# Two self attentions rewritten: dense float32 queries against masked keys, and scores laid out by query, in a two-block transformer kernel

**Profile.** The page is one execution under the profiler, slowest core; times in us unless marked ns, Lnnn a source line. Parts: engine busy times, 40 slices in busy tenths (PEclk is TensorE's granted clock), DMA queues, the critical chain, the costliest instruction groups (busy, mean ns, idle before and its releaser), DMA issues.

```text
span 102.4 us, 1960 instructions; the slowest of 8 cores (101.4 to 102.4 us)
## 1 busy us (share of the span) xinstructions
PE 90.3 (88%) x705; PEld 73.7 (72%) x705; DVE 52.1 (51%) x144; ACT 54.7 (53%) x125; POOL 24.1 (23%) x44
## 2 busy tenths in 40 slices
PE   4989999999979998789798999999999997589590
PEld 3765677657738667449595899889989995389390
DVE  5371899993045781047407788841201324992351
ACT  0806859877942636739594265562263314738050
POOL 6099600896002500004304010000000003150300
PEclk9999999999999999999999999999999999999999
DMA  1799999998000000000000000000000000000000
GB/s 23 202 273 413 314 317 298 342 331 252 13 0 0 0 0 0 6 0 0 0 0 0 6 0 0 0 0 0 6 0 0 0 0 0 0 0 6 0 0 26
DMA packets 2856, 7.24 MB, mean 71 GB/s; under 512 B 448, under 2 KB 2208, under 8 KB 2464
## 3 DMA queue, kind: packets, MB, share of 16 engines
q1 hardware_dynamic: 1888, 6.64, 20.0%
q10 hardware_dynamic: 960, 0.49, 2.1%
HBM read 7.06 MB, written 0.07 MB: 70 GB/s over the span
## 4 chain that ended last, share of the span: by engine, by line
PE 63%; DVE 17%; ACT 6%; POOL 4%; issue 4%; DMA 3%; DVEq 0%; ACTq 0%; POOLq 0%
PE bank L320 8%; PE bank L609 7%; POOL rstd L936 4%; PE bank L402 4%; PE bank L574 4%; DMA x<-x_in 3%; PE bank L553 3%; PE bank L389 2%; ACT probs L720 2%; DVE mxc L880 2%; PE bank L345 2%; PE bank L648 2%; DVE z L839 2%; PE bank L539 2%; PE bank L544 2%
## 5 line engine op out<-in xcount | busy, mean ns | idle before, releaser
L936 POOL TENSOR_TENSOR rstd<-ve,minus_half 128x1 f32<-128x1 f32 x10 | 5.5, 552 | 53.2 <-DVE ve L836 53.0
L695 ACT ACTIVATE probs<-bank 128x512 f32<-128x512 f32 x24 | 13.2, 602 | 6.7 <-PE bank L600 4.9
L822 DVE RECIPROCAL rden<-bank 128x8 f32<-128x8 f32 (+2 forms) x10 | 2.1, 206 | 21.4 <-PE bank L609 11.3
L851 DVE TENSOR_REDUCE mx<-bank 128x2 fp32r<-128x512 f32 x16 | 10.0, 684 | 0.2 <-PE bank L368 0.2
L539 PE MATMUL bank<-blank 128*128 128x256 f32 x42 | 8.6, 322 | 0.0
L609 PEld LDWEIGHTS bank<-v,probs 128*128 128x128 f32 x64 | 7.6, 192 | 0.2
L609 PE MATMUL bank<-v,probs 128*128 128x65 f32 x64 | 7.6, 272 | 0.0
L832 DVE BATCH_NORM_STATS2 stats<-bank 128x6 f32<-128x128 f32 x8 | 2.4, 295 | 10.3 <-PE bank L553 4.1
L539 PEld LDWEIGHTS bank<-blank 128*128 128x128 f32 x42 | 6.5, 207 | 0.5 <-issue 0.2
L661 ACT ACT_TABLE_LOAD x4 | 5.1, 1283 | 2.8 <-issue 2.8
L944 POOL TENSOR_TENSOR xb<-x,rows 128x128 f32<-128x128 f32 x9 | 4.1, 459 | 8.2 <-DVE x L868 8.1
(11 more groups left out here) (160 smaller groups left out, 215.9 us busy)
## 6 DMA issues: line engine op xcount, KB each, us to landing
wd<-wd_in SPq DMA_DIRECT2D x1, 1792.0 KB, 20.6
kv<-kv_in SPq DMA_DIRECT2D x1, 1536.0 KB, 10.9
wc<-wc_in SPq DMA_DIRECT2D x1, 1536.0 KB, 15.9
wb<-wb_in SPq DMA_DIRECT2D x1, 704.0 KB, 6.7
wa<-wa_in ACTq DMA_DIRECT2D x3, 128.0 KB, 5.3
rows<-rows_in SPq DMA_DIRECT2D x1, 384.0 KB, 5.2
x<-x_in SPq DMA_DIRECT2D x1, 128.0 KB, 3.5
wa<-wa_in SPq DMA_DIRECT2D x1, 128.0 KB, 4.1
```

Of the source, the lines that this page charges most:

```text
L695: act.activation(probs[:, slot_of[(*step, k)], :], ps[:], ACT.Exp, scale=SCALE0 if ph == "sa0" else SCALE1).then_inc(done, 1)
L851: dve.tensor_reduce(mx0[:, :, n, 32 * (2 * half + g) + 3 * HD0], ps[:].rearrange("p (q k) -> p q k", q=QT), AX_X, ALU.max, negate=True).th ...
L936: pool.tensor_tensor(rstd[:, i:i + 1], ve[:, i:i + 1], minus_half[:], ALU.pow).then_inc(rstd_set, 1)
```

**Old kernel.**

- two timed runs: 103.79 and 111.51 us (median 107.65)
- profiled execution: 104.15 us, span of its slowest core 102.4 us
- spans of the eight cores: 101.4 to 102.4 us, granted TensorE clock 1.00 on all
- PE busy: 90.3 us, 88% of the span, 705 matmuls
- VectorE, ScalarE, GpSimd busy: 52.1, 54.7, 24.1 us
- chain of work that ended last: PE 63%, VectorE 17%, ScalarE 6%, GpSimd 4%
- DMA: 7.24 MB, in the first 27 us

**Task.**

```python
# block 0: 16 heads of 8, x is 256 x 128
h = layernorm(x, ln1_g, ln1_b)
q, k, v = h @ wq.T + bq, h @ wk.T + bk, h @ wv.T + bv      # heads of 8
p = softmax(q_h @ k_h.T * 8 ** -0.5)                       # 256 x 256 a head
x = x + concat(p @ v_h) @ wo.T + bo
...                                                        # cross attention, MLP with gelu
# block 1: 16 heads of 64
h = layernorm(x, g1, b1)
p = softmax((h @ Wq_h) @ (h @ Wk_h).T * 64 ** -0.5)        # own 128 queries x 256 keys a head
x = concat(p @ (h @ Wv_h)) @ Wo1 + bo1 + x
...                                                        # cross attention, GEGLU
```

**Modification.** In `sa0` the query and key weights are packed densely by ScalarE, so one projection each (`q0`, `k0`) replaces four. GpSimd makes four masked copies of the keys (`kp`, float32, and `kph`, fp32r); `b0` reads `qh` and `kph`, and the scores by key (`c0`) are float32 matmuls of `kp` and `qf` into four banks, to which `e0` adds the negated maxima by fp32r matmuls that use the broadcast maxima as weights and the identity as the moving side. The biases are gathered by a small matmul (`bd`). In `sa1` full scores are made once, by query (`r1`, three fp32r matmuls a head); VectorE takes the maximum, ScalarE the exponential with the row sum, GpSimd (VectorE for pairs 6 and 7) divides, PE turns the probabilities (`x1`), VectorE copies them, and `pv1` has the values as weights and the probabilities as the moving side, two heads in column halves. The ring has eight banks until the first use of the sums. Several `pre` steps move in the order. The diff, cut to its core:

```diff
 ACT_ROWS = (0,)
+NP = 4
+DVE_NORMED = (6, 7,)
+ACT_TURNED = ()
...
-sa0: ln ln nm nm T pre: hot sa0: T pre: hot hot sa0: k0 q0 kr q0 k0 b0 b0 kr q0 k0 q0 kr pre: hot sa0: v0 m0 b0 v0 c0
-b0 pre: hot sa0: c0 b0 k0 pre: ck0 sa0: m0 b0 kr pre: hot sa0: c0 b0 c0 pv0 m0 b0 c0 pv0 m0 o0 c0 c0 c0 pre: cv1 sa0:
-pv0 pv0 o0 o0 o0 oT ca0: ln ln sa0: oT wo0 ca0: nm sa0: wo0 pre: ck1 ca0: up nm T pre: hot ca0: T up q0c q0c n0 n0
-pre: qk ca0: x0 s0 a0 x0 pre: hot hot hot ca0: a0 pvc0 pre: hot ca0: pvc0 o0 o0 ff0: ln ca0: oT oT ff0: ln nm ca0: wo0
-wo0 pre: g1 ff0: nm up T T w1 up w1 sa1: ln ff0: w1 sa1: ln nm nm ff0: w1 w2 pre: qk hot sa1: T T split split t1 t1 up
-v1 v1 b1 b1 t1 v1 t1 b1 mc v1 b1 c1 c1 c1 up c1 pv1 mc pv1 c1 c1 c1 c1 pv1 o1 pv1 o1 o1 wo1 ca1: ln sa1: o1 ca1: nm up
-sa1: wo1 wo1 wo1 pre: vw ca1: T s1 s1 pre: hot ca1: s1 nr nr s1 pT pre: hot hot ca1: pT nr pre: hot ca1: pvc1 nr pT pT
-ff1: ln ca1: pvc1 pvc1 pvc1 pre: hot hot ff1: nm up pre: hot hot hot ff1: T wp wp wp wp w2
+pre: hot sa0: ln ln nm nm T pre: hot hot sa0: T pre: hot hot sa0: bd q0 k0 v0 v0 b0 b0 c0 b0 e0 b0 b0 pre: ck0 sa0: c0
+e0 b0 pv0 b0 b0 pv0 c0 e0 c0 e0 o0 o0 pv0 pv0 o0 o0 ca0: ln ln sa0: oT oT wo0 ca0: nm sa0: wo0 pre: ck1 ca0: nm T pre:
+hot ca0: T up q0c up q0c n0 n0 s0 x0 pre: hot ca0: a0 x0 pre: hot hot ca0: a0 pvc0 pre: hot hot hot ca0: pvc0 o0 o0
+ff0: ln ln nm ca0: oT ff0: nm ca0: oT ff0: up ca0: wo0 wo0 pre: cv1 ff0: T up T sa1: ln pre: qk ff0: w1 w1 sa1: ln
+ff0: w1 sa1: nm ff0: w1 w2 pre: qk hot sa1: nm T split T split up up t1 t1 v1 r1 r1 r1 r1 n1 n1 n1 t1 n1 t1 v1 x1 v1
+v1 r1 x1 r1 n1 x1 r1 n1 x1 r1 n1 pv1 x1 pv1 n1 x1 x1 wo1 x1 pv1 pv1 wo1 ca1: ln sa1: wo1 ca1: nm sa1: wo1 pre: g1 ca1:
+up T s1 s1 s1 nr s1 pre: vw ca1: pT pT pvc1 nr pT pT pvc1 pvc1 pvc1 nr pre: hot hot ca1: nr ff1: ln pre: hot ff1: nm T
+pre: hot ff1: up pre: hot ff1: wp wp wp wp w2
...
-EXPS = [(s, k) for s in SCHEDULE if s[0] in ("c0", "c1", "pT", "s0") for k in range({"c0": 2, "s0": 4}.get(s[0], 1))]
+FIRST_SUMS = ("w2", "ff0", 0)
+EXPS = [(s, k) for s in SCHEDULE if s[0] in ("e0", "x1", "pT", "s0") for k in range({"e0": 4, "s0": 4}.get(s[0], 1))]
...
 def __init__(self, size, **uses):
-    self.use, per_bank, n = {}, [0] * size, 0
+    self.use, self.per_bank, n = {}, [0] * (size + 1), 0
     for s in SCHEDULE:
+        if s == FIRST_SUMS:
+            n = 0
+        lent = SCHEDULE.index(s) < SCHEDULE.index(FIRST_SUMS)
         for k in range(uses.get(s[0], 0)):
-            per_bank[n % size] += 1
-            self.use[s, k] = (n % size, per_bank[n % size])
+            b = n % (size + lent)
+            self.per_bank[b] += 1
+            self.use[s, k] = (b, self.per_bank[b])
             n += 1
         if s[0] == "hot":
-            self.use[s, 0] = (n % size, per_bank[n % size] + 1)
+            b = n % (size + lent)
+            self.use[s, 0] = (b, self.per_bank[b] + 1)
...
 elif kind in ("q0", "k0"):
     pe.wait_ge(*taken(("T", ph, QT - 1)))
-    pe.wait_ge(wa_loaded[i], 16)
...
+    pe.wait_ge(dense_set, 1 if kind == "q0" else 2)
+    ps, full = free(step)
+    pe.matmul(ps[:, 0:TOK], dense[:, 0 if kind == "q0" else 1, :], h[:], start=True, stop=True).then_inc(full, 1)
+elif kind == "bd":
+    pe.wait_ge(every_set, 1)
+    ps, full = free(step)
+    pe.matmul(ps[:, 0:2 * NT0], every[:], v("bqs", 0, 2 * NT0), start=True, stop=True).then_inc(full, 1)
...
     n, half = divmod(i, 2)
-    pe.wait_ge(*taken(("q0", ph, n)))
-    pe.wait_ge(*taken(("k0", ph, n)))
+    pe.wait_ge(hi_set, hi_n.at(("q0", ph, 0)))
+    pe.wait_ge(hi_set, hi_n.at(("k0", ph, 0)))
+    if n:
+        pe.wait_ge(kph_set, n)
     two = [free(step, k) for k in range(2)]
     for q in range(QT):
         for g, (ps, full) in enumerate(two):
-            r = 32 * (2 * half + g)
-            ins = pe.matmul(ps[:, q * TOK:(q + 1) * TOK], qs[r:r + 32, n, tile(q)], ks[r:r + 32, n, :],
+            r = R * (2 * half + g)
+            ins = pe.matmul(ps[:, q * TOK:(q + 1) * TOK], qh[r:r + R, tile(q)], kph[r:r + R, n, :],
                             start=True, stop=True, tile_position=(r, 0))
             if q == QT - 1:
                 ins.then_inc(full, 1)
-elif kind == "m0":
-    pe.wait_ge(*taken(("b0", ph, 2 * i + 1), 1))
+elif kind == "c0":
+    pe.wait_ge(*taken(("q0", ph, 0)))
+    pe.wait_ge(kp_set, i + 1)
+    for k in range(QT):
+        for g in range(4):
+            ps = free(step, g)[0] if k == 0 else bank[banks.use[step, g][0]]
+            r = slice(R * g, R * g + R)
+            pe.matmul(ps[:, k * TOK:(k + 1) * TOK], kp[r, i, tile(k)], qf[r, :], start=k == 0, stop=False,
+                      tile_position=(R * g, 0), skip_group_check=True)
+elif kind == "e0":
     if i == 0:
-        pe.wait_ge(ident_set, 2)
...
+        pe.wait_ge(ident_set, 1)
+    for g in range(4):
+        pe.wait_ge(*taken(("b0", ph, 2 * i + g // 2), g % 2))
+        b, _ = banks.use[("c0", ph, i), g]
+        for q in range(QT):
+            ins = pe.matmul(bank[b][:].rearrange("p (k q) -> p k q", k=QT)[:, :, tile(q)],
+                            mx0[:, q, i, g:g + 1].broadcast_to([P, P]),
+                            identr[:].unsqueeze(1).broadcast_to([P, QT, P]), start=False, stop=True, skip_group_check=True)
+        ins.then_inc(bank_full[b], 1)
 elif kind == "pv0":
-    pe.wait_ge(*taken(("c0", ph, 2 * i + 1), 1))
+    pe.wait_ge(*taken(("c0", ph, i), 3))
     if i == 0:
         pe.wait_ge(*taken(("v0", ph, QT - 1)))
     ps, full = free(step)
     for k in range(QT):
         for g in range(4):
-            slot = slot_of["c0", ph, 2 * i + g // 2, g % 2]
+            slot = slot_of["e0", ph, i, g]
...
+elif kind == "r1":
+    pe.wait_ge(hi_set, hi_n.at(("t1", ph, i // 2)))
+    pe.wait_ge(*taken(("t1", ph, i // 2)))
     pe.wait_ge(h_split, 2 * QT)
-    for k in range(2):
...
+    ps, full = free(step)
+    for g in range(2):
+        n = 2 * i + g
+        ins = three(ps[:, g * TOK:(g + 1) * TOK], (th[:, n, :], tl[:, n, :]), (hh[:], hl[:]))
+    ins.then_inc(full, 1)
+elif kind == "x1":
+    pe.wait_ge(*normed_at(i))
+    ps, full = free(step)
+    for g in range(2):
+        for t in range(QT):
+            ins = pe.transpose(ps[:, tile(QT * g + t)], pn[:, i % NP, g, tile(t)], ident)
+    ins.then_inc(full, 1)
 elif kind == "pv1":
-    ps, full = free(step)
-    pe.wait_ge(*taken(("c1", ph, 2 * i + 1)))
     if i == 0:
         pe.wait_ge(*taken(("v1", ph, 3)))
-    for n in range(4):
+    ps, full = free(step)
+    for w2 in range(2):
+        pair = 2 * i + w2
+        pe.wait_ge(*taken(("x1", ph, pair)))
         for t in range(QT):
-            ins = pe.matmul(ps[:, n * V1C:(n + 1) * V1C], probs[:, slot_of["c1", ph, QT * i + t, 0], tile(n)], v65[:, t, 4 * i + n, :],
-                            start=t == 0, stop=t == QT - 1)
+            for g in range(2):
+                ins = pe.matmul(ps[HD1 * g:HD1 * g + HD1, tile(w2)], v64[:, t, 2 * pair + g, :],
+                                probs[:, slot_of["x1", ph, pair, 0], tile(QT * g + t)],
+                                start=t == 0, stop=t == QT - 1, tile_position=(0, HD1 * g))
     ins.then_inc(full, 1)
...
     residual(ph, 0, sums[:, 0:D])
-pe.wait_ge(*taken(("o1", ph, i)))
+pe.wait_ge(*taken(("pv1", ph, i)))
...
-for n in range(1, NT0):
...
+for a, (name, loaded) in enumerate((("wq0", wq0_loaded), ("wk0", wk0_loaded))):
+    act.wait_ge(loaded, 16)
+    tripled = w(name, 0, 4 * P).rearrange("c (n g s d) -> c g n s d", n=NT0, g=4, d=HD0)
+    act.activation(dense[:, a, :].rearrange("c (g n d) -> c g n d", g=4, d=HD0), tripled[:, :, :, 0, :], ACT.Copy).then_inc(dense_set, 1)
 for step in SCHEDULE:
...
 elif kind == "q0":
+    ps, _ = filled(step)
     act.wait_ge(bias_set, 1)
-    ps, _ = filled(step)
-    act.activation(neg[:, i, :], ps[:, 0:TOK], ACT.Identity, bias=minus_bias[:, i:i + 1], scale=v("subq")).then_inc(hi_set, 1)
+    act.activation(qh[:], ps[:, 0:TOK], ACT.Identity, bias=bias[:, 0:1]).then_inc(hi_set, 1)
 elif kind == "k0":
-    ps, _ = filled(step)
...
+    ps, done = filled(step)
+    act.wait_ge(bias_set, 1)
+    act.activation(kph[:, 0, :], ps[:, 0:TOK], ACT.Identity, bias=part_bias[:, 1, 0:1], scale=part[:, 0:1]).then_inc(hi_set, 1)
+    act.activation(kf[:], ps[:, 0:TOK], ACT.Identity, bias=bias[:, 1:2]).then_inc(done, 1)
+elif kind == "e0":
+    for g in range(4):
+        ps, done = filled(("c0", ph, i), g)
+        act.activation(probs[:, slot_of[(*step, g)], :], ps[:], ACT.Exp, scale=SCALE0).then_inc(done, 1)
+elif kind == "r1":
+    ps, done = filled(step)
+    act.wait_ge(less1_set, i + 1)
+    for g in range(2):
+        n = 2 * i + g
+        ins = act.activation(pn[:, i % NP, g, :], ps[:, g * TOK:(g + 1) * TOK], ACT.Exp, bias=less1[:, n:n + 1],
+                             accum_out=rsum1[:, n:n + 1])
+    ins.then_inc(done, 1)
+elif kind == "x1" and i in ACT_TURNED:
+    ps, done = filled(step)
+    act.activation(probs[:, slot_of[(*step, 0)], :], ps[:], ACT.Copy).then_inc(done, 1)
...
```

(102 more changed lines are left out.)

72 lines of the change are left out of this document (10 added, 62 removed).

**Predicted.** VectorE was taken to bound the first self attention and PE the second. From 104.15 us, minus 2 and minus 3.2 gave 99.0 us, between 95.5 and 103.5.

**Outcome.** Run time went down by 4.3%.

The changed kernel takes 0.957 of the time before (95% interval 0.951 to 0.962). Its executions have a median of 99.86 us and a lowest of 98.78 us (11 runs); the kernel before has 108.36 and 103.75 us (10 runs). The medians contain executions in which one or more cores ran at a clearly lower granted clock; the ratio leaves those out, and so compares with the 104.15 us of the profiled execution. The profiled execution after took 99.69 us, its slowest core has a span of 97.9 us, the others 95.9 to 97.0.

The account below looks back on a forecast made before the run.

Parts of the forecast that it names:

- The second attention: Second self attention: PE, full at 25.00 of 25.00 us, saves about 4.7 us; 3.2 us credited as pairs cross five engines.
- The first attention: First self attention: VectorE, busy 9.99 of 10.50 us, sheds a net 2.7 us; 2 us credited as PE comes near full.
- The moved preparation steps: Preparation steps placed elsewhere in the order: put at zero gain or loss.
- The rival: PE limits first attention, 3 us back; second's chain does not overlap, 6 us back; about 108 us; slower by over 2%: 0.12.

**Why the forecast came near in sum and was wrong in its parts.**

The forecast was 99.0 us from 104.15, a ratio of 0.951; measured was 0.957 (0.951 to 0.962), or 99.6 us on that scale. The direction was right. That the size came near is luck in part: of the 5.2 us forecast, 2 us were credited to a cause that did not act, and 3.2 us to one that brought 4.3.

**The main cause is the exchange of roles in the second self attention, where the values became the weights.** That phase fell from 29.53 to 25.27 us, 4.26 of the 4.5 us of span, and PE's work in it fell by the same 4.26 us (28.90 to 24.64), with 0.63 us of idle time in both kernels. With the probabilities made weights again, everything else as changed, the phase took 30.19 us and the kernel was no faster than before (ratio 1.006, interval 0.996 to 1.016). Of that loss of 4.9 us, 2.8 are the passes, 0.9 the turns of the result that come back with them, and 0.9 waits at the end. Sixteen passes with 128 weight columns take 1.73 us, with 64 columns in two halves of the array 1.02 us; whether the columns or the halves bring this was not separated.

**The second attention: right mechanism, size too small.** The forecast counted PE's work and found 4.7 us less (4.6 with its own 0.12 and 0.06 us multiplied out), then credited 3.2 for fear that maximum, exponential, division, turn and copy would not overlap. They did: in 22.50 us in the middle of the phase PE was busy for all 22.50, VectorE for 16.54, ScalarE for 13.59. The estimates held: 0.71 us a pair for scores (0.72 forecast), 0.44 us for four turns (0.48), 64 ns for a value pass (60). GpSimd's division of a pair took 1.04 us, not 2 x 0.61. The full 4.7 would have been nearer than the discount.

**The first attention: the failed step.** The forecast read "VectorE is full: 9.99 us busy of 10.50" as the bound, found 2.7 us less work on it, and credited 2 us. On the slowest core the phase from the first normalised tile to its end went from 25.13 to 24.92 us, 0.2 us less; on the median core from 24.98 to 23.83. VectorE was not the bound: with the row maxima over half of the keys, 4 us less on VectorE, the kernel before lost only 0.27 us in this phase and the changed one nothing. The same row of the profile that gave 9.99 us for VectorE gave 10.08 for PE. From the first row maximum to the end of the phase VectorE's work fell by 2.05 us and PE's by only 0.87 (19.52 to 18.65 us), and the stretch fell by 0.83. The forecast saw that float32 scores and the matmuls for the maxima (1.08 and 1.12 to 1.16 us a step, four steps each) would fill PE, but did not let that limit its 2 us. Of the 0.83 us the new steps bring 0.5: with the first attention alone put back, the stretch took 20.43 us against 19.95. PE's amount of work alone does not set the length either. The old steps had less of it (17.69 us) in a longer stretch, as PE waited there for ScalarE's last exponentials; and a run that halved the score step brought PE to wait 1.14 us for GpSimd's masked keys and then to half clock on all cores.

**A term that was missing: the load.** The forecast had no price for loading 256 KB of query and 256 KB of key weights whole before the first projection. On the slowest core the key weights' transfer ended 7.75 us after it began, and the first maximum came 4.97 us after the first normalised tile, where it was 4.35 before. With the weights dense in memory, 64 KB each and no packing, the slowest of the cores had 3.81, the rest of the phase stayed at 19.95, and the kernel's ratio was 0.952 (0.949 to 0.956); that interval overlaps with the changed kernel's, so the gain in the total is not shown, only that in the phase.

**The moved preparation steps, put at zero.** In the profiled cores the phases from the first cross attention on, without the second self attention, changed by -0.88, +0.52, +0.30 and +0.33 us, 0.27 more in sum; and 0.35 us of the first attention's gain came with what had moved out of it. What the forecast did not see is a risk: the moved products had kept PE occupied in waits. Five profiled executions share the changed kernel's first cross attention. In three of them one or two of eight cores fell to about half clock there and took 15.2 in place of 13.8 us; in the other two, the changed kernel's own among them, none did. With the product back in its wait one core of eight still fell, and the others took 14.9 to 15.0 us at full clock. So the cause of these falls stays open.

**The rival.** The forecast's strongest other side had two halves. In the first attention PE was as full as VectorE already before the change; the stretch behind the first maximum gave 0.83 us, so less than the 2 credited but no loss. PE waiting on the copies in the second attention did not occur, and the 108 us did not either.

**What to carry to other kernels.**

Where two engines are both about 95% busy in a stretch, take neither for the bound until a run has made one of them lighter; the engine with the same share in the same row is the first rival. When one operand of a matmul is narrow, try it as the weights, with two of them in the halves of the array: here 64 value columns as weights took 64 ns a pass, and 128 probability columns as weights 108 ns. Before moving work out of a wait, ask what the engine will do there instead: here 1.93 us of product moved out of the first attention shortened it by 0.35 us at most, because PE then waited for ScalarE.

**What the runs showed of the hardware that was not expected.**

- Less work for PE can cost time. Halving one kind of its passes (1.08 to 0.51 us a step) opened a gap of 1.14 us (on the core least hit), and the granted clock fell to 0.50 for 5 us or more on all eight cores; the kernel went from 98.8 us at best to 101.6 at best (about 0.8 us of that is a weight product moved back into the cross attention in the same run).
- The fall differs by core in one execution: in the kernel with dense weights two of eight cores had a mean of 0.58 over 3 us of the first cross attention, at a cost of 1.5 us each, and the others stayed at 1.00 in the same stretch of the same program.
- The wait for one 256 KB transfer differed enough by core to move the first row maximum by 1.6 us (3.37 to 4.97 us after the first normalised tile; 6.43 us on one core in another run), and only the slowest core counts.
- GpSimd took 614 ns to multiply 128x256 float32 numbers and 1040 ns for 128x512.
